# A DLRM tower on one core: lookup tables on 128 partitions, a tenth looked-up table, wider comparisons, the dense part opened once in PSUM, and a new order of all engines

**Profiler page.** One profiled execution on the slowest core, in us unless ns is written; L12 is line 12 of the kernel. 1 busy time (PEld: TensorE's weight loads), 2 busy tenths in 40 slices (PEclk: granted clock), 3 DMA queues, 4 the chain that ended last, 5 costly groups with the idle time before them and its releaser, 6 DMA issues.

```text
span 140.5 us, 2278 instructions
## 1 busy us (share of the span) xinstructions
PE 103.6 (74%) x892; PEld 80.9 (58%) x892; DVE 63.2 (45%) x128; ACT 66.1 (47%) x93; POOL 71.4 (51%) x77
## 2 busy tenths in 40 slices
PE   5910985946997219735995598999996998968791
PEld 5900753814856016514774275588886887848590
DVE  5443329049190066092856549024554133542332
ACT  4215059076592093295919779545642333312020
POOL 2378787787787787777777777780000000020100
PEclk9998577797589965895599959999999999999999
DMA  2674444594575644544444421220522614345100
GB/s 46 187 190 159 148 162 149 173 233 147 177 227 156 183 146 162 159 144 157 148 148 154 139 58 40 61 56 23 80 31 72 90 34 75 53 78 80 42 13 1
DMA packets 19255, 16.09 MB, mean 115 GB/s; under 512 B 12845, under 2 KB 15145, under 8 KB 19245
## 3 DMA queue, kind: packets, MB, share of 16 engines
q1 hardware_dynamic: 16842, 11.14, 27.5%
q0 software_dynamic: 2272, 4.56, 13.0%
q10 hardware_dynamic: 130, 0.26, 0.7%
HBM read 14.45 MB, written 1.50 MB: 114 GB/s over the span
## 4 chain that ended last, share of the span: by engine, by line
DMA 62%; SPq 13%; PE 8%; ACT 8%; DVE 5%; issue 2%; DVEq 0%
DMA table<-in_tbl 51%; DMA gram_dram<-gram 10%; SPq L234 7%; SPq L243 5%; DVE low L516 4%; ACT high L640 3%; ACT XT L631 2%; PE h L503 2%; PE gram L390 2%; DMA Z<-gram_dram 2%; PE tp L351 1%; ACT XT L663 1%; SPq L248 1%; PE aux L417 1%; PE gram L366 1%
## 5 line engine op out<-in xcount | busy, mean ns | idle before, releaser
L323 POOL DMA_INDIRECT rows<-in_cold_table,cold_row x68 | 69.0, 1015 | 24.4 <-issue 20.4
L366 PE MATMUL gram<-onehot,high 125*128 125x512 f32 x72 | 39.0, 542 | 26.9 <-DVE onehot L528 14.5
L366 PEld LDWEIGHTS gram<-onehot,high 125*128 125x128 f32 x72 | 17.8, 247 | 37.8 <-DVE low L516 21.3
L368 PE MATMUL gram<-onehot,low 125*128 125x512 f32 x72 | 35.3, 490 | 0.0
L528 DVE TENSOR_TENSOR onehot<-ids_all,aux 125x512 fp32r<-125x512 int32 x50 | 30.7, 681 | 0.4 <-DMA ids_all<-in_ids_hot 0.4
L516 DVE TENSOR_TENSOR low<-table,high 125x1024 fp32r<-125x1024 f32 x9 | 11.1, 1233 | 39.7 <-ACT high L640 39.7
L640 ACT CAST high<-table 125x1024 fp32r<-125x1024 f32 x9 | 9.4, 1045 | 34.8 <-DMA table<-in_tbl 34.8
L631 ACT COPY XT<-tp 128x512 f32<-128x512 f32 (+1 forms) x16 | 16.7, 1047 | 10.7 <-PE tp L351 10.7
L368 PEld LDWEIGHTS gram<-onehot,low 125*128 125x128 f32 x72 | 17.9, 249 | 3.5 <-issue 0.5
L541 DVE COPY gram<-gram 128x216 f32<-128x216 f32 (+1 forms) x34 | 11.0, 365 | 17.5 <-PE gram L390 14.3
L390 PE MATMUL gram<-XT 128*59 128x54 f32 x512 | 16.6, 220 | 0.4 <-ACT XT L631 0.3
(11 more groups left out here) (31 smaller groups left out, 53.9 us busy)
## 6 DMA issues: line engine op xcount, KB each, us to landing
table<-in_tbl SPq DMA_DIRECT2D x9, 500.0 KB
ids_all<-in_ids_hot SPq DMA_DIRECT2D x8, 250.0 KB
gram_dram<-gram SPq DMA_DIRECT2D x15, 91.1 KB
rows<-in_cold_table,cold_row POOLq DMA_INDIRECT x68, 3.9
w1p<-in_w1pairs SPq DMA_DIRECT2D x1, 702.0 KB
w1d<-in_w1dense SPq DMA_DIRECT2D x1, 512.0 KB, 17.5
w_sb<-in_w SPq DMA_DIRECT2D x1, 512.0 KB
Z<-gram_dram SPq DMA_DIRECT2D x8, 58.5 KB
```

What stands on the lines that cost most here:

```text
L323: pool.indirect_dma_start(rows[:, t, c, :], None, cold_table, bass.IndirectOffsetOnAxis(ap=cold_row[:, t, c:c + 1], axis=0)).then_inc(rows ...
L366: nc.tensor.matmul(look_bank[o % 2][:, :], high[:, o % 2, j, :], onehot[:, j, :], start=(i == 0), stop=False)
L368: last = nc.tensor.matmul(look_bank[o % 2][:, :], low[:, o % 2, j, :], onehot[:, j, :], start=False, stop=(i == HJ - 1))
```

**Old kernel.**

| | before |
|---|---|
| time, median of 3 executions (lowest to highest) | 144.19 us (143.92 to 146.46) |
| span of the profiled execution, first to last instruction | 140.5 us |
| own time of the profiled execution | not recorded beside its span |
| mean granted TensorE clock | 0.879 of full speed |
| granted clock at 7.5 to 20, 20 to 40, 40 to 90, 90 to 140.5 us | 0.73, 0.74, 0.83, 1.00 |
| busy: TensorE matmul, VectorE, ScalarE, GpSimd | 103.6, 63.2, 66.1, 71.4 us |
| matmuls of the lookups, median of one, x144 | about 0.39 us; next one starts 0.23 us later at the full clock, 0.42 us later at the low one |
| ScalarE copy of a lookup out of PSUM, x9 | 1.06 us median |
| gathers, x68, first and last start | 5.4 and 93.8 us, one each 1.3 us |
| all DMA engines, 49 to 66 us | 151 GB/s; load queue 28.4% of 16 engines, gathers 17.9% |
| all DMA engines, 2 to 11 us in 40 slices | up to 401 GB/s |

**Reference program.**

```python
# B = 512, D = 128, 26 tables of 1000 to 125000 rows, F = 27
e = stack([tbl_f[ids[:, f]] for f in range(26)], axis=1)            # 512 x 26 x 128
combined = concatenate([dense[:, None, :], e], axis=1)              # 512 x 27 x 128
interactions = einsum('bfd,bgd->bfg', combined, combined)
z = concatenate([dense, interactions[:, triu_i, triu_j]], axis=1)   # the 351 pairs above the diagonal
h = concatenate([z, dense], axis=1)                                 # 512 x 607
h = maximum(h @ W_top1 + b_top1, 0)                                 # 512
h = maximum(h @ W_top2 + b_top2, 0)                                 # 256
y = h @ W_top3                                                      # 512 x 1
```

**Patch.**

- Table 0 (1250 rows) becomes a tenth looked-up table. Each such table is padded to a multiple of 128 rows (1024 and 1280) and lies on 128 partitions, with 8 or 10 rows to each. 64 gathers are left, and tables have three buffers instead of two.
- The one-hot matrix has two buffers. VectorE compares three chunks (four for table 0) in one instruction, ScalarE always two. All transposes inside the lookup stage stand behind a lookup instead of inside it.
- Fills of tiles 0 to 2 take four whole tables each; only the last tile is filled by quarters. The gathered rows have two buffers instead of four, so gathers of tiles 2 and 3 wait for transposes of tiles 0 and 1. Z has two buffers instead of four.
- The dense part of layer 1 is computed once into the four PSUM banks of layer 1, and the pairs' matmuls are added on top of it there; the addition on VectorE and the copy in SBUF are gone, and the bias goes into the relu.
- The orders of TensorE, VectorE and ScalarE behind the lookups are new. Writes and reads of the last tile's products are spread over SyncE, ScalarE and GpSimd.

```diff
...
-HOT = [f for f in range(NTBL) if ROWS[f] == min(ROWS)]
+HOT = [f for f in range(NTBL) if ROWS[f] == min(ROWS)] + [0]
 COLD = [f for f in range(NTBL) if f not in HOT]
 ORDER = HOT + COLD
 NH, NC = len(HOT), len(COLD)
...
+HJ = [-(-ROWS[f] // P) for f in HOT]
+KINDS = sorted(set(HJ))
+JMAX = max(HJ)
+ACT_N = 2
+DVE_N = [(n - ACT_N) // 2 for n in HJ]
...
-GRP = P // QUAD
-NQTR = P // QUAD
+GRP = 4
 QG = (NC - 1) // GRP
...
+BASE = [sum(ROWS[COLD[i]] for i in range(c)) for c in range(NC)]
+TBUF = 3
+IBUF = 3
+WARM_UP = 16
+REST = (NC - 1) % GRP
+FILLS = [(t, cs) for t in range(NT - 1) for cs in ([0, 1, 2, 3], [4, 5, 6, 7], [8, 9, 10, 11], [12, 13, 14, 15])]
+PER_TILE = len(FILLS) // (NT - 1)
+FILLS += [(NT - 1, list(range(1 + REST)))] + [(NT - 1, list(range(1 + REST + QG * i, 1 + REST + QG * (i + 1)))) for i in range(NQ)]
+FILLS = FILLS[:-1] + [(NT - 1, FILLS[-1][1][:-1]), (NT - 1, FILLS[-1][1][-1:])]
 NFILL = len(FILLS)
+assert NC == 16 and QG == 3 and REST == 3
...
+def slot_of_column():
+    return [64 * (c // 64) + 2 * (c % QUAD) + (c // QUAD) % 2 for c in range(P)]
...
-        ids_all = sb("ids_all", [HP, IDS_RING, B], i32)
-        rows = sb("rows", [P, NT, NC, D])
...
+        ids_all = sb("ids_all", [P, IBUF, B], i32)
+        rows = sb("rows", [P, 2, NC, D])
...
-        Z = sb("Z", [PK, NT, KT, P])
+        Z = sb("Z", [PK, 2, KT, P])
...
+                if o >= TBUF:
+                    sp.wait_ge(low_ready, o - TBUF + 1)
+                sp.dma_start(table[:, o % TBUF, 0:HJ[o], :],
+                             hot_tables[o].rearrange("(p j) d -> p j d", j=HJ[o])).then_inc(table_in[o % TBUF], 16)
             def load_ids(o):
...
+                if o >= IBUF:
+                    sp.wait_ge(onehot_made, 2 * (o - IBUF + 1))
+                    sp.wait_ge(dist_ready, ACT_N * (o - IBUF + 1))
+                sp.dma_start(ids_all[:, o % IBUF, :],
+                             ids_hot[o, :].partition_broadcast(P)).then_inc(ids_all_in[o % IBUF], 16)
...
+            for t in range(NT - 1):
+                sp.wait_ge(gram_in, NB * (t + 1))
                 for q in range(NQ):
...
+                    write_products(sp, t, q, gram_out[t])
+                sp.wait_ge(gram_out[t], 16 * NQ)
+                if t >= 2:
+                    sp.wait_ge(h1_done, M1 * (t - 1))
                 for k in range(KT):
                     read_back(sp, t, k)
-                if t < NT - 1:
-                    read_diagonal(sp, t)
+                read_diagonal(sp, t)
+            sp.wait_ge(gram_in, NGRAM)
+            write_products(sp, NT - 1, 0, gram_out[NT - 1])
+            write_products(sp, NT - 1, 1, gram_out[NT - 1])
+            sp.wait_ge(gram_out[NT - 1], 16 * 2)
+            sp.wait_ge(gram_out_act, 16)
+            sp.wait_ge(gram_out_pool, 16)
+            sp.wait_ge(h1_done, M1 * (NT - 2))
+            read_back(sp, NT - 1, 0)
+            read_back(sp, NT - 1, 2)
...
             for n, (t, gathers) in enumerate(FILLS):
+                if t >= 2:
+                    pool.wait_ge(transposed, PER_TILE * (t - 1))
                 for c in gathers:
                     pool.indirect_dma_start(
-                        rows[:, t, c, :], None, cold_table,
+                        rows[:, t % 2, c, :], None, cold_table,
                         bass.IndirectOffsetOnAxis(ap=cold_row[:, t, c:c + 1], axis=0)
                     ).then_inc(rows_in[n], 16)
...
+                for j in range(HJ[o]):
+                    if j in (0, DVE_N[o]):
+                        pe.wait_ge(onehot_made, 2 * o + j // DVE_N[o] + 1)
+                    if j == 2 * DVE_N[o]:
+                        pe.wait_ge(onehot_act, o + 1)
+                    nc.tensor.matmul(look_bank[o % 2][:, :], high[:, o % 2, j, :], onehot[:, o % 2, j, :],
+                                     start=(j == 0), stop=False)
+                    last = nc.tensor.matmul(look_bank[o % 2][:, :], low[:, o % 2, j, :], onehot[:, o % 2, j, :],
+                                            start=False, stop=(j == HJ[o] - 1))
+                last.then_inc(onehot_used, 1)
...
+                pe.wait_ge(xt_in, PER_TILE * (t + 1) if t < NT - 1 else
+                           (PER_TILE * t + 2 + n - NB * t if n < NGRAM - 2 else NFILL))
...
+            def dense_part(m):
+                nc.tensor.matmul(h1_bank[m][:, :], w1d[:, 0, m * P:(m + 1) * P],
+                                 denseT[:, :, :].rearrange("d t p -> d (t p)"), start=True, stop=True,
+                                 skip_group_check=True)
+            def pairs_part(t, m, k):
+                if t >= 1 and k == 0:
                     pe.wait_ge(h1_in, M1 * (t - 1) + m + 1)
...
+                last = nc.tensor.matmul(h1_bank[m][:, t * P:(t + 1) * P], w1p[:, k, m * P:(m + 1) * P], Z[:, t % 2, k, :],
+                                        start=False, stop=(k == KT - 1), skip_group_check=True)
+                if k == KT - 1:
+                    last.then_inc(h1_done, 1)
+            def layer1(t):
+                pe.wait_ge(z_in[t], 16 * (KT + 1))
+                for m in range(M1):
+                    for k in range(KT):
+                        pairs_part(t, m, k)
+            def layer2(t):
+                for k in range(M1):
+                    pe.wait_ge(h1_in, M1 * t + k + 1)
+                    if k == 0 and t >= 1:
+                        pe.wait_ge(h2_in, t)
+                    last = nc.tensor.matmul(h2_ps, h1[:, t % 2, k, :], w2_sb[:, k, :], start=(k == 0), stop=(k == M1 - 1))
+                last.then_inc(h2_done, 1)
...
             for o in range(NH):
                 lookup(o)
-                if o == DENSE_AFTER[0]:
+                if o >= 1:
+                    transposes(o - 1)
+                if o == 3:
                     pe.wait_ge(w1s_ready, 1)
                     pe.wait_ge(dense_in, 16)
-                if o in DENSE_AFTER:
-                    dense_layer1(DENSE_AFTER.index(o))
+                if 3 <= o < 3 + M1:
+                    dense_part(o - 3)
             pe.wait_ge(look_out, NH)
             pe.wait_ge(dense_xt, 1)
             pe.wait_ge(pad_ready, NT)
+            for n in range(0, 4):
+                grams(n)
             pe.wait_ge(w_in, 16 * W_LOADS)
+            for n in range(4, 8):
+                grams(n)
             transposes(9)
-            grams(0, 0)
             transposes(10)
-            grams(0, 1)
+            layer1(0)
             transposes(11)
-            grams(0, 2)
-            grams(0, 3)
+            layer2(0)
+            for n in range(8, 12):
+                grams(n)
             transposes(12)
-            grams(1, 0)
+            layer1(1)
             transposes(13)
...
+            grams(12)
+            layer2(1)
             transposes(14)
-            grams(2, 1)
-            grams(2, 2)
+            grams(13)
+            layer1(2)
             transposes(15)
-            grams(2, 3)
-            layer1(0, 0)
+            grams(14)
+            layer2(2)
             transposes(16)
...
             transposes(17)
...
+            grams(15)
+            grams(16)
+            for k in range(KT):
                 pe.wait_ge(z_in_last[k], 16)
-                if k == 0:
-                    pe.wait_ge(h1_in, M1 * (NT - 2) + m + 1)
                 if k == KT - 1:
                     pe.wait_ge(diagonal_in_last, 16)
...
+                for m in range(M1):
+                    pairs_part(NT - 1, m, k)
+            layer2(NT - 1)
...
+            def compare(o, half):
+                if half == 0:
+                    dve.wait_ge(ids_all_in[o % IBUF], 16 * (o // IBUF + 1))
+                if o >= 2 and half == 0:
+                    dve.wait_ge(onehot_used, o - 1)
+                n = DVE_N[o]
+                c = first_id(HJ[o]) + half * n
+                nc.vector.tensor_tensor(onehot[:, o % 2, half * n:(half + 1) * n, :],
+                                        ids_all[:, o % IBUF, :].unsqueeze(1).to_broadcast([P, n, B]),
+                                        row_id_ps[:, c:c + n].unsqueeze(2).to_broadcast([P, n, B]),
+                                        ALU.is_equal).then_inc(onehot_made, 1)
...
+            for o in range(NH):
+                compare(o, 0)
                 lower_part(o)
...
+                compare(o, 1)
+                if o == 0:
+                    clear_pad(3)
+                if o == 2:
+                    dve.wait_ge(w1d_in, 16)
+                    nc.vector.tensor_add(w1d[:, 0, :], w1d[:, 0, :], w1d[:, 1, :]).then_inc(w1s_ready, 1)
+            for n in range(0, 8):
+                empty_grams(n)
             output(0)
-            add_dense(1, 2)
-            add_dense(1, 3)
+            for n in range(8, 13):
+                empty_grams(n)
             output(1)
...
+            empty_grams(13)
+            empty_grams(14)
             output(2)
-            for m in range(M1):
-                add_dense(3, m)
+            empty_grams(15)
```

(137 more changed lines are left out.)

288 lines of the change are left out of this document (50 added, 238 removed).

**Predicted.** Table loads bound the kernel until about 91 us; afterwards ScalarE was to pace lookups. Lookups ending at 74 us plus a 61 us tail gave a 135 us span, with 3.7 us added 138.5 us, range 129 to 149.

**Outcome.** The kernel now needs 10.8% less time.

| | before | after |
|---|---|---|
| time, median (lowest to highest) | 144.69 us (143.92 to 146.46) | 129.67 us (127.9 to 130.04) |
| ratio to before, 95% interval | | 0.892 (0.880 to 0.904) |
| span of the profiled execution | 140.5 us | 127.6 us (own time 129.46 us) |
| mean granted TensorE clock | 0.879 | 0.933 |
| last lookup out of PSUM | 91.3 us | 61.6 us |

The kernel became 10.8% faster. The ratios here compare fast executions alone, the medians are of all executions. The forecast of 138.5 us had the right direction, and the time lies just inside the low end of its range, but the gain of 15.0 us is 2.6 times the 5.7 us forecast (it started from a median of 144.19 us).

What follows compares the result with a forecast made beforehand.

Steps and rivals of the forecast that it cites:

- table loads leave the path: Lookup stage: with 128 partitions and a third buffer, loads taking 15 to 18 us per pair of tables stop pacing the kernel.
- ScalarE then paces a lookup: Lookup stage: once loads are off the path, ScalarE's 5.6 us of instructions per lookup set the pace; TensorE needs 4.5 to 7.7.
- the part behind them: From the last lookup to the end: 48 us before, counted as 61 us in the new order, giving back much of the gain.
- 3.7 us between span and time: Whole kernel: amount added to the forecast span of 135 us to get the forecast time of 138.5 us.
- the price of a lookup: Lookup stage: 6.3 us per looked-up table with handoffs; ten from 9.5 us on end at about 74 us, 17 us earlier.
- handoffs: Lookup stage: allowance on top of ScalarE's 5.6 us of instructions, bringing the estimate for a lookup to 6.3 us.
- the two extra chunks of table 0: Lookup stage: two extra chunks counted in the ten lookups that were to end at about 74 us.
- a low TensorE clock: Lookup stage: a TensorE step takes 0.42 us at the low clock instead of 0.23, 16 steps per lookup.
- the strongest way to slower: Low TensorE clock, lookups at 7.5 us ending at 86, tile 3 gathers late: 151 us; slower by over 2% had chance 0.21.
- the order: Behind the lookups: tile 2 grams behind layer 1 of tile 0, tile 3's last three groups behind layer 1 of tile 2; 61 us.

**Why the forecast had the direction right and the size wrong.**

The forecast had four steps: table loads leave the path; ScalarE then paces a lookup at 6.3 us, so that the lookups end at 74 us; the part behind them takes 61 us instead of 48 (the trace of the kernel before has 49.2); the sum is a span of 135 us and, with 3.7 us between span and time, 138.5 us. Measured were 61.6 us, 66.0 us, a span of 127.6 us and 129.67 us. The lookups were forecast 12.4 us too long, the part behind them 5.0 us too short, and the 3.7 us are 1.9 us in the profiled execution (129.46 against 127.6). The 3.7 us were the difference between a median and one span, whose own time isn't recorded. That the first two errors partly cancel, which brought the time inside the range, is luck.

**The main cause of the gain: 128 partitions instead of 125 for the loads.** With this one part alone, the old kernel fell from 144.3 to 118.4 us (ratio 0.818, 0.812 to 0.824), and the last lookup was emptied at 58.1 us instead of at 91.3. With this one part undone, the changed kernel took 163.2 us, and its last lookup was emptied at 93.2 us. A third table buffer alone on 125 partitions left the time as it was (144.06 against 144.29 us). From 20 to 40 us all DMA engines together were 96% busy and moved 293 GB/s on 128 partitions, 57% and 175 GB/s in the same kernel on 125. By the Trainium skill (DMA: Bandwidth & Descriptors, section Why a DMA increments its semaphore by 16 and not by 1) a transfer uses the largest number of engines up to 16 that divides the slowest dimension of both sides, which makes 5 for 125 partitions and 16 for 128. The traces agree: in the changed kernel from 20 to 40 us, at most five packets of the load queue were under way at once for 72% of the time on 125 partitions and for 6% on 128, while a 4 KB packet took 0.165 and 0.164 us. The records don't name the engine of a packet, so that these were 5 and 16 engines is not itself measured.

**Right: the loads leave the path.** They held 51% of the chain of waits before and 13% after.

**The step that failed: the price of a lookup, forecast at 6.3 us and measured at 5.14.** Two things were wrong in it. First, I added up durations of ScalarE's instructions, 5.6 us, and put 0.7 us of handoffs on top. But neighbouring instructions overlap, and the distance from start to start is what counts. ScalarE in the changed kernel, one lookup (start, duration, instruction):

```profile
46.30 1.20 ACT L506 COPY XT<-tp 128x512 f32<-128x512 f32 x1
...
47.24 1.11 ACT L525 CAST high<-table 128x1024 fp32r<-128x1024 f32 x1
...
48.22 1.37 ACT L535 ACTIVATE dist<-ids_all,minus_row_id 128x512 f32<-128x512 int32 x2
...
49.62 1.06 ACT L540 ACTIVATE onehot<-dist 128x1024 fp32r<-128x1024 f32 x1
50.59 1.08 ACT L518 COPY XT<-gram 128x512 f32<-128x512 f32 x1
...
51.44 1.21 ACT L506 COPY XT<-tp 128x512 f32<-128x512 f32 x1
```

The durations add up to 5.82 us, the starts lie 0.94, 0.98, 1.40, 0.97 and 0.85 us apart, 5.14 in all, and there is no handoff to add, because ScalarE has always something to do. Over the whole stage the distance averaged 5.23 us. Ten lookups at 1.07 us less are 10.7 of the 12.4 us by which this stage was missed; about 1.5 us more had been added for the two extra chunks of table 0, and the distances of the last two lookups, 5.36 and 4.61 us, show no such addition. That ScalarE is the engine that paces was right: an extra copy that held it for 0.47 us per lookup lengthened a lookup from 5.14 to 5.60 us. Second, I left room for a low TensorE clock, as the old trace had 0.74 to 0.83 there, and made it the strongest way to slower. But the clock was low only where lookups waited for tables: it was 1.00 from 20 to 60 us once the loads were fast, and 0.76 to 0.91 in the same kernel with slow loads. At the full clock TensorE needs about 4.8 us of a lookup (16 steps of 0.23, 0.60 of transposes, about 0.5 of dense part where a lookup has one), less than ScalarE.

**Right in kind, short by 5 us: the part behind the lookups gives time back.** It was 49.2 us, I forecast 61, it is 66.0. The only reason I gave for the loss was the order, and that is only part of it. With 128 partitions as the only change, in the old order, this part also took 59.8 us (58.1 to 117.9): the gathers' last start stayed at 93.0 us, against 93.8 before, and the chain of waits ran along them. So part of the loss comes with the earlier end of the lookups, whatever the order.

The new order costs time on top. The gram groups of tile 2 stand behind layer 1 of tile 0, and the last three of tile 3 behind layer 1 of tile 2, and each of these two layers waits for a round trip to DRAM (TensorE sat idle 5.46 and 1.13 us ahead of them). SyncE's rounds began at 66.2, 75.9, 89.0 and 109.1 us. With gram groups moved ahead of those layers, and the lists of VectorE and ScalarE following that order, they began at 65.0, 74.6, 84.4 and 100.2 us, and the kernel took 120.4 instead of 129.7 us. In the profiled executions the part behind the lookups took 58.8 us instead of 66.0, so 7.2 us are the order's, and 1.2 us more lay in the unchanged lookups. Two things are longer in the changed kernel's chain of waits than in the old one's:

```profile
77.53 4.70 PE h L356 x24
...
99.21 2.96 PE h L356 x24
...
109.93 5.69 DMA gram_dram<-gram
...
118.18 4.85 PE h L356 x24
```

The stages around the two long layers (stretch, its length, busy time and instructions of TensorE matmul, TensorE weight load, VectorE, ScalarE and GpSimd, granted clock, DMA share, GB/s):

```profile
77.00:83.00 6.00, 5.47 (x31) 5.42 (x32) 0.00 (x0) 1.76 (x5) 4.48 (x6) 0.65 0.58 109
...
118.00:124.00 6.00, 5.82 (x29) 5.70 (x30) 0.00 (x0) 1.14 (x4) 0.00 (x0) 0.65 0.03 10
```

Layer 1 of tile 0 and of tile 3 take 4.70 and 4.85 us and not 2.96. TensorE had sat idle 5.46 and 9.61 us ahead of them, and its granted clock averages 0.65 there, part of it at the low level (1.2 GHz), while the old kernel's last layer 1 took 3.05 us at a clock of 1.00 behind 0.94 us of idle time. And the last tile's four writes of products are in DRAM 6.5 us after the first is issued (109.10 to 115.63), against 4.8 us from SyncE's first write in the old kernel (125.31 to 130.10), where a fourth write had been issued earlier. Together these are about 5 us, as much as the forecast lacked; that they are the same 5 us was only added up and not tested.

**Where the rest of the possible gain went.** The whole change (129.7 us) is 11.3 us slower than its 128 partitions alone in the old kernel (118.4 us). By their ratios to the kernel before, 0.892 and 0.818, the difference is 9%. The profiled executions differ by 9.7 us (127.6 and 117.9): 3.5 us in the lookups (61.6 and 58.1) and 6.2 us behind them (66.0 and 59.8). The 6.2 us are less than the 7.2 us that the better order gave back. No gain in the pace of the lookups shows from the second one-hot buffer and the wide comparisons: the copies that empty them follow each other every 5.23 us in the changed kernel (13.5 to 60.6 us, nine distances) and every 5.21 us in the old one with 128 partitions (15.3 to 57.0 us, eight distances). The tenth table adds one such step for four gathers less. Each of these parts alone on top of the 128 partitions was not tried.

**What to carry to other kernels.**

When one queue's loads sit on the chain of waits while the DMA engines are far from busy, look at the partition count of the loads before adding buffers: padding 125 to 128 gave 18% here, a third buffer alone nothing. For the stage that becomes the next limit, price an in-order engine by the distance between starts of its instructions, not by the sum of their durations. When the early stage gets shorter, redo the order of the late one: work that starts a round trip belongs ahead of work that waits for an earlier one.

**What the runs showed of the hardware.**

- Loads to 125 partitions and to 128 differ far more than by 3 in 128: 175 and 293 GB/s for all queues together in the same stretch of the same kernel, with DMA shares of 0.57 and 0.96. At most five packets of the load queue were under way at once for 72% and for 6% of that time, and a 4 KB packet took 0.165 and 0.164 us.
- TensorE's granted clock was 0.76 to 0.91 in lookups that waited for loads and 1.00 in the same lookups without such waits. The same 24 matmuls took 4.70 and 4.85 us behind 5.5 and 9.6 us of idle time, at a granted clock that averaged 0.65, and 2.84 to 2.96 us behind 1.1 us or none. A short wait was no guarantee: with one more ScalarE copy per lookup in the changed kernel, layer 1 of tile 2 took 4.59 us behind 1.1 us of idle time, and 2.96 us behind the same wait without that copy.
- Spreading four writes of 91 KB over three issuing engines did not bring their data in sooner: 6.5 us from the first issue to the last landing, against 6.8, 6.3 and 6.0 us in the three rounds that SyncE issued alone, though the issues themselves ended after 1.64 us instead of 3.27 to 4.04.
- Two ScalarE copies of 128x512 out of the same PSUM bank took 0.57 us into plain rows and 1.12 us into XT, where neighbouring elements lie 128 bytes apart.
